# The order of the value and key projections in the attention stage of a decoder layer

## What was changed

Within a step, the two projections that end TensorE's work change places. Their banks, semaphores and matmuls stay as they are, and so does the order on the other engines.

```diff
                     if has(s0, g, 0):
+                        project(s, g, 2, bank_v, v_copied, v_proj)
                         project(s, g, 1, bank_k, k_biased, k_proj)
-                        project(s, g, 2, bank_v, v_copied, v_proj)
             tiles(pe, tile)
```

## The program it belongs to

```python
q  = apply_rope(rmsnorm((x @ Wq + bq) per head, qn_w), pos)
lk = apply_rope(rmsnorm((x @ Wlk + blk) per head, kn_w), pos)
lv = (x @ Wlv + blv) per head
entries = softmax-weighted sums of blocks of 16 tokens
ck, cv = apply_rope(rmsnorm(entries @ Wk + bk)), entries @ Wv + bv
local      = softmax(mask(q @ lk.T * scale)) @ lv
compressed = softmax(concat(mask(q @ ck.T * scale), q . sink_k)) @ [cv; sink_v]
out = (0.5 * (compressed + local)) per token @ Wo + bo
x = layernorm(x + out)
```

## Baseline

| | |
|---|---|
| time, median of 3 runs | 1042.89 us |
| time of the profiled execution | 1042.16 us |
| its span | 1040.3 us |
| TensorE busy, matmuls | 964.2 us (93%) |
| VectorE busy | 749.8 us (72%) |
| GpSimd busy | 541.5 us (52%) |
| ScalarE busy | 441.0 us (42%) |
| matmuls of the projections (L580) | 1152, 301.6 us |
| TensorE busy between 300 and 500 us | 198.51 of 200 us, granted clock 1.00 |
| VectorE, GpSimd and ScalarE busy in the same stretch | 168.38, 158.99 and 103.95 us |

### Profiler output for the unedited kernel

The page is one execution under the profiler, slowest core; times in us unless marked ns, Lnnn a source line. Parts: engine busy times, 40 slices in busy tenths (PEclk is TensorE's granted clock), DMA queues, the critical chain, the costliest instruction groups (busy, mean ns, idle before and its releaser), DMA issues. The chain is left out here.

```text
span 1040.3 us, 17723 instructions
## 1 busy us (share of the span) xinstructions
PE 964.2 (93%) x6029; PEld 786.0 (76%) x6029; DVE 749.8 (72%) x1562; ACT 441.0 (42%) x899; POOL 541.5 (52%) x679
## 2 busy tenths in 40 slices
PE   0759999999999999999999999798899999999996
PEld 0447888888888888888888887596688788788775
DVE  5868788889878888888888887274654665665554
ACT  2324555555455555545555545352323323323321
POOL 2557888787788778778878878130110210200000
PEclk9889999999999999999999999899899999999998
DMA  9360000000000000000000002250000000000000
GB/s 312 155 175 9 11 7 15 15 0 15 15 10 5 15 10 5 15 15 10 5 15 10 5 10 85 56 189 0 1 1 1 2 1 21 0 0 20 1 21 21
DMA packets 25749, 33.28 MB, mean 32 GB/s; under 512 B 2988, under 2 KB 22492, under 8 KB 24820
## 3 DMA queue, kind: packets, MB, share of 16 engines
q1 hardware_dynamic: 22564, 31.44, 9.1%
q10 hardware_dynamic: 3088, 1.40, 0.5%
q0 software_dynamic: 64, 0.01, 0.0%
HBM read 28.66 MB, written 4.19 MB: 32 GB/s over the span
## 5 line engine op out<-in xcount | busy, mean ns | idle before, releaser
L580 PE MATMUL psum<-w_split,x_parts 128*128 128x512 f32 x1152 | 301.6, 407 | 5.2 <-PEq L172 4.4
L580 PEld LDWEIGHTS psum<-w_split,x_parts 128*128 128x128 f32 x1152 | 211.0, 192 | 46.3 <-issue 4.6
L832 POOL TENSOR_TENSOR arena<-arena,rot_s 128x256 f32<-128x256 f32 x128 | 157.7, 1250 | 70.9 <-issue 38.1
L1361 PE MATMUL psum<-w_split 128*128 128x512 f32 (+1 forms) x672 | 170.5, 403 | 0.3
L1646 POOL TENSOR_TENSOR stats<-stats 128x4 f32<-128x4 f32 (+1 forms) x13 | 2.7, 204 | 298.9 <-DVE stats L1459 123.3
L1361 PEld LDWEIGHTS psum<-w_split 128*128 128x128 f32 (+1 forms) x672 | 123.2, 189 | 29.2 <-issue 1.7
L843 POOL TENSOR_TENSOR stats<-stats 128x8 f32<-128x8 f32 x64 | 122.6, 1916 | 5.0
L708 ACT ACTIVATE arena<-arena 128x1024 f32<-128x1024 f32 x64 | 67.8, 1060 | 133.8 <-DVE arena L792 133.8
L847 POOL TENSOR_TENSOR arena<-arena,stats 128x1024 f32<-128x1024 f32 x64 | 121.4, 1897 | 5.0
L608 PE MATMUL psum<-wo,arena 128*128 128x256 f32 x512 | 122.7, 383 | 1.4 <-ACT arena L703 1.4
L608 PEld LDWEIGHTS psum<-wo,arena 128*128 128x128 f32 x512 | 93.0, 192 | 12.0 <-ACT arena L703 1.8
(11 more groups left out here) (225 smaller groups left out, 1615.5 us busy)
## 6 DMA issues: line engine op xcount, KB each, us to landing
x<-in_x SPq DMA_DIRECT2D x1, 2048.0 KB, 8.0
arena<-in_Wq SPq DMA_DIRECT2D x1, 2048.0 KB, 15.3
wo<-in_Wo SPq DMA_DIRECT2D x1, 2048.0 KB, 23.6
arena<-in_Wlk SPq DMA_DIRECT2D x1, 2048.0 KB, 28.2
qk_bias<-in_Wlv SPq DMA_DIRECT2D x1, 2048.0 KB, 15.3
arena<-in_xT SPq DMA_DIRECT2D x16, 128.0 KB, 2.2
cw_scratch<-x SPq DMA_DIRECT2D x8, 256.0 KB, 3.9
arena<-in_x SPq DMA_DIRECT2D x16, 128.0 KB, 2.1
```

The lines of the kernel that those rows point to most:

```text
L580: last = nc.tensor.matmul(bank[:, :], xs[:, k, :], w_split[:, i, part, k, g * GW:(g + 1) * GW], start=n == 0, stop=n == 5)
L832: last = nc.gpsimd.tensor_tensor(halves(part[:, i]), halves(src[:, i, :, 0:ROT])[:, :, ::-1, :], mem["rot_s"][:, i, :].rearrange("p (a b) ...
L1361: last = nc.tensor.matmul(bk[0:n, :], gu[:, which, p, k, cols], xs[:, k, :], start=m == 0, stop=m == 5)
```

## Expected

TensorE was taken to set attention's pace, busy 198.5 of 200 us. Added waits of the scores, 0.8, 0.6, 0.7 and 0 us by step, made 2.1 us a tile, about 33 us over 16 tiles: 1076 us, between 1064 and 1086.

## Timing with the edit

New time over old: 1.0308, so slower.

The kernel with the values ahead of the keys took 1076.97 us, the median of 4 runs (1071.64 to 1077.78), against 1042.62 us before (one run more than in the table above): a ratio of 1.0308, with a 95% interval of 1.0274 to 1.0341. It is slower by 34.35 us. Instructions, their number and the order on every engine but TensorE are the same.

What follows compares the result with a forecast made beforehand.

Steps and rivals of the forecast that it cites:

- Six matmuls are 1.5 us, and nobody needs the values early: TensorE's projections: keys come about 1.5 us later, values earlier; ScalarE copies values only after squaring the biased queries and keys.
- The delay less the slack of each step: 0.8, 0.6, 0.7 and 0 us: Scores on TensorE: extra wait in a tile's first to fourth step, from keys 1.5 us late less each step's slack.
- the lateness that VectorE already had: Second step: VectorE already came late to the bias, scores waited 0.3 us; this hides part, leaving about 0.6 us more.
- GpSimd's normalisation has over 2 us in hand and takes the shift: GpSimd's normalisation in attention: slack of over 2 us, claimed to absorb the later keys, so no loss was added.
- 2.1 us a tile and 16 tiles are 33 us: Whole attention loop: the scores' added waits in four steps make 2.1 us a tile, about 33 us over 16 tiles.
- The other way out, that the slack swallows the whole shift: ScalarE's and VectorE's slack absorbs everything, present waits of 4.2 us end: about 1038.5 us; chances 0.03 faster, 0.03 same.

## Review

### Why the kernel became slower, and how far the prediction had it

The main cause: with the values projected first, the bias of the keys starts 1.4 us later in three steps of every four (1.20 us ahead of the next turning transposes before, 0.20 us behind them after). ScalarE squares the biased queries and keys, and only then copies the turned queries and keys of an earlier step, although these do not depend on the late keys at all. The scores need the copy, and TensorE, which was busy 99% of this stage, waits 30.2 us in all where it had waited 6.5. With the squares moved behind these copies, and the keys just as late, that wait is 1.3 us, and the kernel takes 1053.52 us in place of 1076.97. The same move on the kernel before gives about 1 us. The 12.6 us that remain over the kernel before on the same chip (1040.92 us) come in the main from a second limit, GpSimd's normalisation in the first step of each tile. That the squares block what stands behind them is seen in the timeline: the turned queries are ready at 444.10 us, but ScalarE, which had been idle for 2.97 us, begins the squares at 444.48 and copies the queries only at 445.92. The Trainium skill, "PSUM — Partial Sum Buffer", section "Engine vs sequencer instructions", says that the queues of ScalarE, VectorE and GpSimd are strictly first in, first out; the trace agrees, with 1.82 us between the end of the turned queries and the start of their copy.

The forecast was 1076 us, with a range of 1064 to 1086 us; 1076.97 was measured. Point by point:

- *Six matmuls are 1.5 us, and nobody needs the values early.* Right: the keys' bias moved by 1.4 us in three steps of four, and the values are copied behind the squares as before. Giving ScalarE the values first, which their early projection allows, brought 14 us back of 34 (1061.06 us, 20.1 over the kernel before on the same chip).
- *The delay less the slack of each step: 0.8, 0.6, 0.7 and 0 us.* The scores wait 0.69, 0.41, 0.57 and 0 us longer, so each of the three terms was too high, the second by the most. In the first, third and fourth step the mechanism was right. In the second it was not: the forecast let the late keys push the bias there, less the lateness that VectorE already had. But the bias does not wait for the keys there. Their matmuls end at 453.09 us, and VectorE comes at 453.53, behind its multiplication of the probabilities, which ends right behind GpSimd's normalisation (453.45 against 453.17). So the bias starts 0.30 us behind the turning transposes, where it had been 0.10 ahead of them (431.57 against 431.67). With only three of the six matmuls ahead it starts 0.31 us behind them, and the step loses the same 0.40 us.
- *GpSimd's normalisation has over 2 us in hand and takes the shift.* This step failed, for the first step of each tile. Over 2 us is what the third and the fourth step had (2.46 and 3.55 us before the change); the second had 1.63, and in the first the normalisation ended only 0.46 us ahead of the next transposes (431.21 against 431.67). There VectorE also writes a layer norm and splits the tokens of the next tile ahead of the reduction that GpSimd waits for. With the late keys the normalisation ends 9.67 us into a step that had been 8.74 us long, and the transposes of the next step wait for it: 0.30 us a tile on top of the scores' 0.69, which hide the rest of this delay. With the scores' wait taken away by moving the squares, this limit keeps the step at 9.73 us, 0.99 over before. That is 15.8 us in sixteen tiles, of which the second step, 8.79 us long in place of 9.11, gives back 5.1; 12.6 us of loss were left. Taking 0.75 us of VectorE's work from ahead of the reduction as well brought the step to 9.40 us. One slack had been carried over to all four steps.
- *2.1 us a tile and 16 tiles are 33 us.* 1.96 us a tile were measured, 29.3 us in fifteen tiles. The other 6.3 us lie in filling and draining the pipeline, for which the sum had a sixteenth tile and no more; some 4 us had no term. So that the sum came out within 1 us was in part luck: the terms of the scores were 0.43 us a tile too high, some 7 us in all, and the missing ones, 0.30 us a tile and the 4 us, make some 9.
- *The other way out, that the slack swallows the whole shift.* It did so in the fourth step only (2.0 us of slack). With three matmuls ahead, 0.75 us of lateness, the third step swallowed it too, and so did the scores of the first; what was lost, 0.29 us in the first step and 0.40 in the second, goes back to GpSimd's normalisation, and the loss was 11.4 us, a third and not a half.

Open: after both moves, of the squares and of the layer norm, 8.2 us are left over the kernel before. 0.34 us a tile, 5.4 us in all, are seen in the steps' lengths; that the rest lies in filling and draining was not taken apart. Nor was the lower granted clock in the filling, 0.78 from 60 to 96 us where it was 0.83 from 60 to 93 us before.

### What to carry to other kernels

An order on one engine that looks free, because nobody waits for either result, sets when every later instruction of an in-order engine may run: follow the delayed result to its first reader, and then look at what stands behind that reader in its engine's program. Read the slack in each kind of step of the loop, not in one, and for every engine on the way; the loss is the delay less the slack, step by step, and a second limit can hide right behind the first. Before moving work on the busiest engine, see whether the reader that blocks can be moved behind what it blocks.

### What the runs showed of the hardware

VectorE's multiplication of the probabilities (L781, 128x256) takes 0.42 to 0.76 us in three steps of a tile and 1.80 us in the first, before and after the change, once the pipeline is filled. Each time it took 1.80 us, GpSimd's normalisation (L847) had started just ahead of it: at 451.27 against 451.65 after the change, ending at 453.17 and 453.45. So it seems held until GpSimd is done. It would also account for VectorE coming late to the keys' bias in the kernel before, and with it for the 0.30 us that the scores of the second step waited there; that was not tried. The Trainium skill, "SBUF — State Buffer", section "Who interferes with whom", says that a VectorE instruction with two inputs in SBUF contends with a GpSimd instruction that reads SBUF, that the pair of ports the two share is an exclusive lock, and that the order of issue decides who blocks. These two rows agree, and so does the subtraction that makes the low part of the tokens: it grew from 0.42 to 0.83 us when VectorE's other work was moved and it came to start while GpSimd's sine products ran, and it ended 0.27 us behind them (431.00 against 430.73).

The layer norm's last operation on VectorE (128x256) took 0.82 us behind the cosines, where GpSimd's sine products run, and 0.41 us ahead of the keys' bias, where GpSimd copies eight columns or rests. That shorter length was not expected; what shortens it was not tried.
